# Attention stage of a two-layer kernel: its loop over sequences written out, its normalising moved to GpSimd, and its routing steps regrouped

### What does this kernel compute?

```python
def _L1_attn_ref(x, Wkqv, bkqv, Wp, bp):
    y = jnp.einsum('bnd,hde->bhne', x, Wkqv) + bkqv[None, :, None, :]
    k = y[..., :Dm]
    q = y[..., Dm:2 * Dm]
    v = y[..., 2 * Dm:]
    A = jnp.einsum('bhnd,bhmd->bhnm', q, k) / jnp.sqrt(jnp.float32(Dm))
    A = jnp.where(mask[None, None], A, -jnp.inf)          # tril
    A = jax.nn.softmax(A, axis=-1)
    sa = jnp.einsum('bhnm,bhmd->bnhd', A, v).reshape(Bm, Nm, Dm)
    return sa @ Wp + bp
...
x = _layernorm(x + _L0_attn_ref(...))
x = _layernorm(x + _L0_ffn_ref(...))
x = _layernorm(x + _L1_attn_ref(...))
x = _layernorm(x + _L1_ffn_ref(...))     # 8 experts, the 2 farthest centroids of each token, hidden 342
```

### What does the change do?

- The loop over sequences 2 to 14 becomes straight code on every engine; the routing of a sequence may now reach into the second sequence after it.
- The outputs of the 16 heads are summed into one of two buffers for a whole sequence. VectorE takes the reciprocals of all of them at once, in head step 1 of the next sequence, and GpSimd multiplies them in one instruction in step 2; before, VectorE did both for every head. TensorE turns the result at the end of step 2 and no longer within it.
- TensorE counts places in step 12 (before 11), VectorE finds slots in step 13 (before 12).
- GpSimd scatters two blocks of rows a step in steps 14 to 17 (before: 3, 3 and 2 in steps 13 to 15).
- The filler rows go by eight plain transfers from the SyncE queue, at rows that it loads from memory, and no longer by eight indirect ones of GpSimd.

```diff
--- before.py
+++ after.py
@@ -784,7 +784,8 @@
         restT = [[sb(f"restT{g}_{j}", [P, n], F16) for g, n in enumerate(width)] for j in range(2)]
         v_parts = [sb(f"v_parts{j}", [P, B * PARTS * PV], BF16) for j in range(2)]
         v_rest = sb("v_rest", [P, B * PV])
-        out_sum, recip = sb("out_sum", [P, B * PV]), sb("recip", [P, B])
+        out_sum = [sb(f"out_sum{j}", [P, H * B * PV]) for j in range(2)]
+        recip = sb("recip", [P, H * B])
 
         ps_low, ps_s2, ps_s3, ps_t0, ps_t1 = (
             ctx.enter_context(nc.psum_tensor(name, [P, S], F32)) for name in ("ps_low", "ps_s2", "ps_s3", "ps_t0", "ps_t1"))
...
@@ -860,30 +861,21 @@
         v_rest_step, v_parts_ready, out_summed = sem("v_rest_step"), sem("v_parts_ready"), sem("out_summed")
         passed, passed_dve = sem("b_passed"), sem("b_passed_dve")
         out_ready_ps = sem("out_ready_ps")
-        recips_ready, out_ready = sem("b_recips_ready"), sem("out_ready")
+        recips_ready, sa_ready = sem("b_recips_ready"), sem("sa_ready")
 
         def steps(step, route):
 
 
-            def one(b, h):
-                k = H * b + h
-                step(b, h, k + 1 < NK, 1 <= k <= NK, k < NK, k >= 2)
             def run(eng):
-                for b in range(2):
-                    for h in range(H):
-                        one(b, h)
-                        if b:
-                            route(b - 1, h)
-                with eng.Fori(2, NG - 1) as b:
-                    for h in range(H):
-                        step(b, h, True, True, True, True)
-                        route(b - 1, h)
+                for k in range(NK + 2):
+                    step(k // H, k % H, k + 1 < NK, 1 <= k <= NK, k < NK, k >= 2)
+                    for older in (1, 2):
+                        g = k // H - older
+                        if 0 <= g and k < NK:
+                            route(g, k % H + H * (older - 1))
                 for h in range(H):
-                    one(NG - 1, h)
-                    route(NG - 2, h)
-                one(NG, 0)
-                one(NG, 1)
-                for h in range(2, H):
+                    route(NG - 2, h + H)
+                for h in range(2 * H):
                     route(NG - 1, h)
             return run
 
@@ -922,14 +914,18 @@
                     wait_alone(sp, normed, B * (g + 1), sp_passed)
                     sp.dma_start(x_all[:, bass.ds(g * S, S)].rearrange("p (i d) -> p i d", d=P),
                                  by_tile(rows[0], ROW)[:, :, 0:P]).then_inc(x3_kept, 16)
-                keep_x3(0)
-                with sp.Fori(1, LOADED) as g:
+                for g in range(LOADED):
                     keep_x3(g)
 
                 for dst, src in expert_loads:
                     sp.dma_start(dst, src).then_inc(experts_in, 16)
                 for g in range(LOADED, NG):
                     keep_x3(g)
+                sp.wait_ge(pads_ready, 1)
+                for e in range(E):
+                    row = sp.value_load(pad_row[0:1, e:e + 1], min_val=0, max_val=E * LIST)
+                    sp.dma_start(rows_dram[bass.ds(row, P), :], filler[:, :]).then_inc(pads_scattered, 16)
+                sp.wait_ge(pads_scattered, 16 * E)
                 sp.wait_ge(filler_stored, 16 * E)
                 sp.wait_ge(experts_in, 16 * len(expert_loads))
                 sp.wait_ge(x3_kept, 16 * NG)
...
@@ -995,6 +989,14 @@
                     pool.wait_ge(v_parts_ready, 3 * k + 2)
                     pool.tensor_tensor(parts[:, :, 2, :], rest, parts[:, :, 1, :], ALU.subtract)\
                         .then_inc(v_parts_ready, 1)
+
+                def normalise(g):
+                    pool.wait_ge(recips_ready, g + 1)
+                    when(pool, saT_ps, g)
+                    pool.sem_inc(pool_passed, 1)
+                    pool.tensor_tensor(sa_heads, out_sum[g % 2][:, :].rearrange("p (h i c) -> p h i c", h=H, c=PV)[:, :, :, 0:DH],
+                                       recip[:, :].rearrange("p (h i) -> p h i", i=B).unsqueeze(3)
+                                       .to_broadcast([P, H, B, DH]), ALU.mult).then_inc(sa_ready, 1)
 
                 def bias_x2T(g):
                     pool.wait_ge(c_ready, 5)
@@ -1056,14 +1058,17 @@
                 def step(b, h, nxt, last, this, older):
                     if nxt:
                         load_head(*before(b, h, -1))
-                    if this and not (isinstance(b, int) and b == 0):
-                        route(b - 1, h)
+                    for older_by in (1, 2):
+                        if this and b >= older_by:
+                            route(b - older_by, h + H * (older_by - 1))
                     if nxt:
                         split_values(*before(b, h, -1))
 
                 def route(g, h):
+                    if h == 1:
+                        bias_x2T(g)
                     if h == 2:
-                        bias_x2T(g)
+                        normalise(g)
                     if h == 5:
                         inverse(g, 0)
                     if h == 8:
@@ -1071,27 +1076,17 @@
                     if h == 10:
                         make_rows(g)
                         keep_tops(g)
-                    if h == 13:
-                        scatter(g, range(0, 3))
-                    if h == 14:
-                        scatter(g, range(3, 6))
-                    if h == 15:
-                        scatter(g, range(6, 8))
+                    if 14 <= h < 18:
+                        scatter(g, range(2 * (h - 14), 2 * (h - 13)))
 
                 def route_alone(g, h):
-                    if isinstance(g, int) and g == NG - 1:
+                    if g == NG - 1 or (g == NG - 2 and h >= H):
                         route(g, h)
                 load_head(0, 0)
                 split_values(0, 0)
                 steps(step, route_alone)(pool)
 
-                pool.wait_ge(pads_ready, 2)
-                for e in range(E):
-                    pool.indirect_dma_start(
-                        out=rows_dram[:, :], out_offset=bass.IndirectOffsetOnAxis(ap=pad_idx[:, e:e + 1], axis=0),
-                        in_=filler[:, :], in_offset=None).then_inc(pads_scattered, 16)
                 pool.wait_ge(scattered, 16 * 2 * B * NG)
-                pool.wait_ge(pads_scattered, 16 * E)
 
             @block.tensor
             def _(pe):
@@ -1164,8 +1159,6 @@
                     last_step = before(b, h, 1)
                     if this:
                         scores(b, h, 3)
-                    if this and h == 2 and not (isinstance(b, int) and b == 0):
-                        turn_sa(b - 1)
                     if last:
                         turn(*last_step, 1)
                     if this:
@@ -1179,9 +1172,9 @@
                         turn(b, h, 0)
                     if last:
                         weighted_values(*last_step)
-                    if isinstance(b, int) and (b, h) == (0, 1):
+                    if (b, h) == (0, 1):
                         centroid_sums()
-                    if isinstance(b, int) and (b, h) == (0, 3):
+                    if (b, h) == (0, 3):
                         centroids_by_value()
 
                 def centroid_sums():
@@ -1198,7 +1191,7 @@
                     pe.matmul(ps_r[:, 0:E], wpT_sb[:, :], id_c[:, P:WD], start=True, stop=True).then_inc(wc_ps, 1)
 
                 def turn_sa(g):
-                    pe.wait_ge(out_ready, H * (g + 1))
+                    pe.wait_ge(sa_ready, g + 1)
                     when(pe, saT_sb, g)
                     when(pe, place_step, PLACE * g)
                     pe.wait_ge(wc_sb, 1)
@@ -1229,13 +1222,13 @@
                     mm.then_inc(place_ps, 1)
 
                 def route(g, h):
-                    if h == 2 and isinstance(g, int) and g == NG - 1:
+                    if h == 2:
                         turn_sa(g)
                     if h == 3:
                         project(g, 0)
                     if h == 6:
                         project(g, 1)
-                    if h == 11:
+                    if h == 12:
                         count(g)
                 queries(0, 0)
                 steps(step, route)(pe)
@@ -1344,31 +1337,18 @@
                                              in1=leadT[j][g][:, :], op0=ALU.mult, op1=ALU.subtract)\
                        .then_inc(rest_ready[g], 1)
 
-                sums = out_sum[:, :].rearrange("p (i c) -> p i c", c=PV)
-
                 def sum_parts(b, h):
                     k = H * b + h
-                    j = h % 2
                     dve.wait_ge(out_ready_ps, k + 1)
-                    when(dve, out_ready, k)
-                    dve.tensor_reduce(sums, out_ps.rearrange("p i (s c) -> p i c s", s=PARTS), AX_X, ALU.add)\
+                    when(dve, sa_ready, b - 1)
+                    dve.tensor_reduce(blk(out_sum[b % 2], h, B * PV).rearrange("p (i c) -> p i c", c=PV),
```

(47 more changed lines are left out.)

### What does the profiler show before the change?

The page is one execution under the profiler, slowest core; times in us unless marked ns, Lnnn a source line. Parts: engine busy times, 40 slices in busy tenths (PEclk is TensorE's granted clock), DMA queues, the critical chain, the costliest instruction groups (busy, mean ns, idle before and its releaser), DMA issues. The chain is left out here.

```text
span 2387.3 us, 65692 instructions
## 1 busy us (share of the span) xinstructions
PE 2132.4 (89%) x16512; PEld 1592.3 (67%) x16513; DVE 1815.2 (76%) x6004; ACT 1577.4 (66%) x4002; POOL 1089.5 (46%) x2301
## 2 busy tenths in 40 slices
PE   5999999998899999999999999999999984999960
PEld 3777777676576766766666666666666653999950
DVE  6888888883488877877877787787778864666658
ACT  2555555554587777777777777777777753666664
POOL 4767675764124344344434334433343434555542
PEclk9999999998899999999999999999999986999985
DMA  1000000000100000000000000000200001222225
GB/s 32 23 26 20 25 21 20 26 20 12 50 2 12 10 10 14 5 10 14 10 8 9 14 5 10 14 8 22 78 14 5 10 15 45 59 60 60 58 73 171
DMA packets 79511, 65.69 MB, mean 28 GB/s; under 512 B 10220, under 2 KB 74360, under 8 KB 78858
## 3 DMA queue, kind: packets, MB, share of 16 engines
q1 hardware_dynamic: 70652, 46.75, 6.6%
q0 software_dynamic: 8704, 17.39, 2.2%
HBM read 33.61 MB, written 22.62 MB: 24 GB/s over the span
## 5 line engine op out<-in xcount | busy, mean ns | idle before, releaser
L1343 DVE SCALAR_TENSOR_TENSOR restT<-ps_t,leadT 128x512 f16<-128x512 f32 (+1 forms) x768 | 459.0, 598 | 164.8 <-ACT leadT L1277 102.8
L1277 ACT ACTIVATE leadT<-ps_t 128x512 f16<-128x512 f32 (+1 forms) x768 | 403.0, 525 | 167.1 <-PE ps_t L1143 166.2
L1126 PE MATMUL ps_s<-xT_all,qm 128*128 (+2 forms) x1024 | 490.1, 561 | 2.6 <-ACT qm L1258 0.8
L1143 PEld LDWEIGHTS ps_t<-ident,p 128*128 128x128 f32 x2560 | 316.2, 141 | 250.2 <-issue 168.2
L1143 PE MATMUL ps_t<-ident,p 128*128 128x128 f32 x2560 | 414.2, 276 | 23.6 <-DVE restT L1343 22.9
L1268 ACT ACTIVATE p<-ps_s,neg_max 128x512 f32<-128x512 f32 (+1 forms) x512 | 325.8, 636 | 91.8 <-DVE neg_max L1333 81.8
L1333 DVE CUSTOM_DVE_ANT_0 ps_s<-ps_s,mask 128x512 f32<-128x512 f32 (+1 forms) x512 | 319.6, 624 | 55.1 <-PE ps_s L1126 53.1
L989 POOL CAST v_parts<-v_all 128x36 bf16 (+1 forms) x256 | 56.9, 222 | 661.0 <-PE ps_o L1157 660.9
L1126 PEld LDWEIGHTS ps_low<-xT_all,qm 128*128 128x128 f32 x1024 | 195.4, 191 | 136.4 <-issue 123.0
L1117 PE MATMUL ps_qm<-xT_all,m_head 128*128 (+1 forms) x512 | 267.1, 604 | 16.3 <-POOL m_head L977 16.0
L261 POOL TENSOR_TENSOR pv_prod<-probs,kv 128x2048 f32<-128x2048 f32 x64 | 259.5, 4076 | 0.1
(11 more groups left out here) (228 smaller groups left out, 4325.8 us busy)
## 6 DMA issues: line engine op xcount, KB each, us to landing
row_in<-rows_dram SPq DMA_DIRECT2D x136, 64.5 KB, 1.8
y<-results SPq DMA_DIRECT2D x32, 256.0 KB, 3.2
xT<-in_xT SPq DMA_DIRECT2D x32, 128.0 KB, 2.1
xres<-in_xT SPq DMA_DIRECT2D x32, 128.0 KB, 2.1
xT_all<-x2T SPq DMA_DIRECT2D x32, 128.0 KB, 2.0
x_all<-rows SPq DMA_DIRECT2D x16, 256.0 KB, 2.6
out_x<-x SPq DMA_DIRECT2D x16, 256.0 KB, 2.2
xT_all<-in_wide SPq DMA_DIRECT2D x1, 2760.0 KB
```

The costliest lines, as they stand in the source:

```text
L1126: mm = pe.matmul(ps_s[n], qm[j][:, n * P:(n + 1) * P], xT_all[:, bass.ds(b * S, (n + 1) * P)], start=True, stop=True)
L1143: mm = pe.transpose(ps_t[g][:, at + n * P:at + (n + 1) * P], probs[i][:, n * P:(n + 1) * P], ident[:, :])
L1277: act.activation(leadT[j][g][:, :], ps_t[g][:, 0:width[g]], ACT.Copy, scale=RAISE)\
L1343: dve.scalar_tensor_tensor(out=restT[j][g][:, :], in0=ps_t[g][:, 0:width[g]], scalar=RAISE, in1=leadT[j][g][:, :], op0=ALU.mult, op1=ALU.s ...
```

### How long did it take before?

| | |
|---|---|
| time, median of 3 runs | 2387.67 us (2385.49 to 2388.11) |
| time of the profiled execution | 2389.06 us |
| its span in the profile | 2387.3 us |
| PE (TensorE) busy | 2132.4 us, 89% |
| DVE (VectorE) busy | 1815.2 us, 76% |
| ACT (ScalarE) busy | 1577.4 us, 66% |
| POOL (GpSimd) busy | 1089.5 us, 46% |

### What was expected?

TensorE was taken to bound attention, busy 79.8 of 84 us, so only its idle time could be won. Four terms (30, 16, 11, 9 us) sum to 66 us, less 4: 2326 us, range 2308 to 2348 us.

### Did it help?

New time over old: 0.9717, so faster.

The changed kernel takes 2319.02 us (median of 8 runs) where the kernel before takes 2387.89 us (8 runs beside them): a ratio of 0.9717 with a 95% interval of 0.9697 to 0.9737, or 67.6 us (62.8 to 72.4 us) won. The profiled execution took 2322.99 us, its span is 2321.1 us.

The account below looks back on a forecast made before the run.

Parts of the forecast that it names:

- the move of the normalising: In attention, GpSimd's new multiplication, sized like a 1.05 us addition, has most of a 5 us step and should stay hidden.
- the turn of VectorE's loop: In attention's loop, straight code removes the boundary's cost, partly seen as TensorE waiting for restT, 12 times: about 30 us.
- The strongest way to a slower end: Attention: fetching straight TensorE code stalls 0.3 us in 256 steps, costing 77 us, ending near 2400 us; slower had chance 0.04.
- Counting a step later: In attention's routing, it removes TensorE's waits for the picked experts, except the last sequence's 6.4 us: 16 us.
- Two scatters a step: In attention, waits for m_head come behind bursts of three scatters; two a step should take away about 11 us.
- Filler by SyncE: At attention's end, eight filler scatters stand alone; SyncE's transfers run beside the last scatters of rows: about 9 us.
- The 4 us that the forecast took off: Deducted from the 66 us sum of the four terms, for waits that move elsewhere.

### Why was the prediction right, and where it was off?

The forecast was 2326 us with a range of 2308 to 2348 us; measured were 2319.02 us, 67.6 us less than before where 62 were forecast. It rested on TensorE as the bound of attention, on four terms, and on the claim that the move of the normalising to GpSimd stays hidden. The terms held in kind; the last claim did not.

**The main cause is the turn of VectorE's loop.** At each turn VectorE did nothing for some 3 us, 33.8 us over 12 turns, and TensorE stood because of it: it waited for restT, VectorE's copy out of a PSUM bank that TensorE needs next, for 22.9 us in all of attention, and for 4.5 us after the change. It is the largest of four causes, not the whole. The kernel before with nothing but straight code on all four engines took 2364.65 us, a ratio of 0.9905 (0.9881 to 0.9929), 22.7 us less than before and a third of the whole gain; with straight code on VectorE alone it took 2369.89 us, 0.9910 (0.9883 to 0.9937), with VectorE's pauses down to 0.4 us and the waits for restT to 4.6 us. The forecast gave 30 us to this term, from the instructions that VectorE got through in 84 us with and without a turn. By the time that is 7 us too much, just outside the interval of 17.0 to 28.4 us; in the attention stage alone the run showed 32.2 us. In that profile the stages behind attention, whose code is the same, took 2360.0 - 1972.9 = 387.1 us where before they took 2387.3 - 2004.9 = 382.4 us; they differ by some us between executions.

What VectorE paused for is, as far as the trace shows, its next instructions. In each of the 12 gaps of the kernel before one 8 KB packet of the kind that brings instructions in arrived, and from 870 to 1870 us there were 70 of them, where straight code on VectorE alone takes 42 and has none of the gaps. The other three engines, in loops in both kernels, had nothing brought in, which fits that VectorE alone paused for 3 us. The packet's own transfer is short, 0.3 us by an estimate from its share (0.6% of 16 engines in 3.0 us); what fills the rest of the pause no row shows.

The Trainium skill, "Runtime: NRT & Kernel Launch", section "Instruction fetch mechanics", says that instructions are prefetched in sequence only, and that a taken branch to code outside the loaded window must have that code fetched before it can go on. The trace agrees: there is a fetch in every gap of some 3 us, and the gaps went with the branch. The same section says that straight code streams by itself, with the cost mostly hidden, and this too the trace bears out: TensorE is busy for 83.5 of 84 us in it. The strongest way to a slower end, stalls of 0.3 us a step as some 10,000 TensorE instructions are brought in, therefore did not come.

**Counting a step later: forecast 16 us, measured 12.2 us.** TensorE counts the rows of each expert one step after it did. With this put back alone it waited for the picked experts in 16 places again, 14.1 us more, and the kernel was 12.2 us slower, give or take 8. The forecast took the whole of TensorE's waits less the last one; the mechanism was right, the size some 4 us too large.

**Two scatters a step: forecast 11 us, measured 13.4 us.** With GpSimd's scatters in bursts of three again, 11.8 us of waits for m_head, the next head's matrix, returned, and the kernel was 13.4 us slower, give or take 8. The mechanism was right. In the changed kernel all 16.0 us of these waits are gone, but 2.7 us of them were one wait behind a pause of GpSimd that is still there, as said below: it moved and was not won.

**Filler by SyncE: forecast 9 us, measured 10.0 us.** With GpSimd's eight filler scatters put back, the kernel was 10.0 us slower, give or take 8, and TensorE's wait for the first routed rows rose from 17.7 to 29.2 us. In the changed kernel GpSimd's last scatter of rows ends at 1931.8 us, and the plain transfers are out by 1930.1 us.

**The move of the normalising: hidden in 15 sequences, not in the last.** This is the step that missed. The forecast gave GpSimd's multiplication most of a step of about 5 us, and took it to stay hidden. It takes 1.08 us, as forecast, and TensorE never waits for it while heads follow. But in the last sequence it stands behind the eight scatters of the sequence before and the bias addition, and TensorE waits 5.8 us where it waited 0.8 us. From the start of the first of these scatters, at 1886.7 us, to the end of the multiplication, at 1903.3 us, are 16.6 us. It is not that two scatters a step take longer to get through: with three, three and two in steps 14 to 16 the stretch is 16.6 us as well, and the wait 5.7 us. Both kernels start scattering in step 14, and the kernel before in step 13.

A part of the 5.8 us is older than the change. GpSimd pauses for 3.2 us ahead of the 114th of its 128 scatters of rows, in each of the eight kernels measured here. In the kernel before TensorE waited 2.7 us for m_head behind it; in the changed kernel no further m_head is needed there, and the pause makes the multiplication late instead: by some 2.4 us, an estimate from GpSimd's casts of v_parts, which come 5 us apart (1879.5, 1884.6 us) until this one, at 1891.9 us. What causes the pause is not shown.

With the normalising back on VectorE the kernel took 2321.23 us (ratio 0.9733, 0.9701 to 0.9765), no different from the changed kernel's 2319.02 us within some 9 us, its waits for restT were 4.6 us where the changed kernel's are 4.5, and its attention stage was 4.8 us shorter. So 497 instructions fewer on VectorE bought nothing that shows: TensorE sets the pace there, and VectorE has idle time of its own: in the changed kernel it waited 137.9 us for ScalarE's leadT alone.

**The sum.** The four single prices, 22.7 + 12.2 + 13.4 + 10.0 us, make 58.3 us; the whole is 67.6 us (62.8 to 72.4). In the attention stage alone they are 32.2 + 12.3 + 13.6 + 10.9 - 4.8 = 64.2 us of 69.0. The first term was measured from the kernel before and the others from the changed one, so they need not add up exactly, and by time the four intervals together leave some 15 us either way (an estimate, added in quadrature). The 4 us that the forecast took off for waits that move elsewhere were right in kind, as the 5 us at the last sequence show, and some luck is in the total, as the count was put too high and the scatters too low. The gain came out 6 us above the 62 us of the forecast, and no single cause of that 6 us is shown.

### What carries over to other kernels?

Look for idle time marked as issue at a regular distance on an engine that is not the bottleneck, look in it for packets of the kind instruction, and see who waits at its end: here 3 us on VectorE at each turn of a loop whose round takes 84 us cost TensorE 1.5 to 2 us each (18.4 us of waits, 22.7 us of time, over 12 turns), and straight code took it away. Where the bottleneck engine is full, move work by what it waits for and not by who is busiest: one step's delay of a consumer and a burst of two in place of three were worth 12 and 13 us, and 512 instructions fewer on VectorE nothing that shows. Work that is put off to a later step meets an empty pipeline at the end of the last round; look there for what it queues in front of.

### What was not expected of the hardware?

A turn of VectorE's loop cost it 2.6 to 3.0 us, as much as four of its 128x512 instructions (0.69 us each), with a packet of instructions in every gap. The Trainium skill, "Advanced Engine Details and Errata", section "Control Flow Timing", has an unconditional branch at about 51 ns and a compare-and-branch at about 108 ns. The measured gap is over 20 times the larger, and the packet in it fits that the fetch and not the branch takes the time. GpSimd, whose loop turned as often and brought no instructions in, showed 2.8 us for issue ahead of m_head in all its 12 turns together.

GpSimd's scatters follow each other with pauses of 0.30 us, but ahead of the 114th it paused for 3.2 to 3.3 us in each of the eight kernels, though the program has no wait there.

In the last sequence the plain transfers of SyncE took 8.06 us for eight, with a row number loaded from memory ahead of each: about 1.0 us apiece. GpSimd's eight took from 1988.5 to 1998.3 us, 9.8 us with the pauses between. That is 1.7 us more, so most of the 10 us won comes from running beside the scatters of rows.
